# A recommendation tower with gathered embeddings: rows gathered in units of 32 samples, and eight table lookups on TensorE instead of seven

### What is the reference?

```python
e = jnp.stack([tbl_0[ids[:, 0]], ..., tbl_25[ids[:, 25]]], axis=1)      # 512 x 26 x 128
combined = jnp.concatenate([e, r_dense_x[:, None, :]], axis=1)
interact = jnp.einsum('bfd,bgd->bfg', combined, combined)
z = interact[:, _TRIU_I, _TRIU_J]                                     # 512 x 351
h = jnp.concatenate([z, r_dense_x], axis=1)
h = jnp.maximum(h @ W_top1 + b_top1, 0.0)                              # 479 -> 512
h = jnp.maximum(h @ W_top2 + b_top2, 0.0)                              # 512 -> 256
y = h @ W_top3
```

### What does the change do?

Two tables ("wide") are still gathered per tile. The other sixteen gathered tables are joined into one array, and one gather takes 32 samples of four tables; four such gathers make a unit of 32 samples, 72 gathers in all. The row number in the joined array is the id plus the first row of its table, added by VectorE after its first compare. A Gram unit waits for its own chunks only, and `ORDER` lists transposes ("turn"), Gram units and layers for all engines. An eighth table is looked up. The hot tables are padded to 1024 rows; VectorE compares against one spread copy of the ids in PSUM, ScalarE against a copy in SBUF that a broadcast DMA brings with each table. Looked-up vectors are moved two tables at a time. The dense rows come in already transposed. The layers' order and the banks of layer 1 differ.

```diff
@@ -38,16 +38,19 @@
 TABLES = 26
 VECTORS = TABLES + 1
 HOT_ROWS = 1000
-HOT = 7
+HOT = 8
 HOT_CHUNKS = 8
-HOT_P = HOT_ROWS // HOT_CHUNKS
 HOT_DVE = 5
 HOT_ACT = HOT_CHUNKS - HOT_DVE
 HOT_DVE_STEPS = ((0, 2), (2, HOT_DVE))
-GATHERED = TABLES - HOT
+HALF = HOT_CHUNKS // 2
+STREAMED = 16
+WIDE = TABLES - HOT - STREAMED
 DENSE = 0
-FIRST_HOT = 1 + GATHERED
-WARM_UP = (6, 5)
+FIRST_WIDE = 1
+FIRST_STREAMED = FIRST_WIDE + WIDE
+FIRST_HOT = FIRST_STREAMED + STREAMED
+WARM_UP = (8, 6)
 TILES = BATCH // P
 QUADS = 4
 ROWS = P // QUADS
@@ -63,15 +66,28 @@
 UNIT_BANKS = 2
 GPU = GPB * UNIT_BANKS
 UNITS = GROUPS // GPU
-CHUNK = BANK // P
-CHUNK_STARTS = (*range(0, FIRST_HOT - 2, CHUNK), FIRST_HOT - 2, FIRST_HOT)
-CHUNKS = len(CHUNK_STARTS) - 1
-EARLY = CHUNKS + 2
-TRANSPOSES = ((0, 1, 2, 4, 4, 4), (0, 1, 2, 4, 6, 6), (0, 1, 2, 3, 4, 6))
+UNIT = GPU * GROUP
+ALL_UNITS = BATCH // UNIT
+BLOCKS = P // UNIT
+PER_UNIT = STREAMED // BLOCKS
+PER_TILE = 1 + UNITS
+CHUNKS = TILES * PER_TILE
+EARLY = 6
+ORDER = (
+    ("gram", 0), ("turn", 6), ("gram", 1), ("gram", 2), ("turn", 7), ("gram", 3),
+    ("layer 1", 0), ("turn", 8), ("gram", 4), ("layer 2", 0), ("turn", 9), ("gram", 5), ("layer 3", 0),
+    ("turn", 10), ("gram", 6), ("turn", 11), ("gram", 7), ("turn", 12),
+    ("layer 1", 1), ("gram", 8), ("turn", 13), ("layer 2", 1), ("gram", 9), ("turn", 14), ("layer 3", 1),
+    ("gram", 10), ("turn", 15), ("gram", 11), ("turn", 16),
+    ("layer 1", 2), ("turn", 17), ("gram", 12), ("layer 2", 2), ("turn", 18), ("gram", 13), ("layer 3", 2),
+    ("gram", 14), ("turn", 19), ("gram", 15), ("layer 1", 3), ("layer 2", 3), ("layer 3", 3),
+)
 H1, H2 = 512, 256
 N1, N2 = H1 // P, H2 // P
-L2_ORDER = (0, 2, 1, 3)
+L1_DVE = ((0, 1), (0, 2))
+L1_ACT = ((2, 3), (1, 3))
+L2_ORDER = ((0, 1, 2, 3), (0, 2, 1, 3))
...
+        hot_ids_sb = sb("hot_ids_sb", [P, 4, BATCH], I32)
...
+        def chunk_of_unit(n):
+            return n // UNITS * PER_TILE + 1 + n % UNITS
         def move_chunk(copy, k):
-            t, c = divmod(k, CHUNKS)
-            s = chunk_slots(c)
-            src = ps_t[:, k % 2, 0:len(s) * P].rearrange("d (s b) -> d b s", b=P)
-            return copy(xt[:, t * P:(t + 1) * P, s.start:s.stop], src)
-        def move_hot(copy, i):
-            return copy(xt[:, :, FIRST_HOT + i], ps_m[:, i % 2, :])
+            t, u = divmod(k, PER_TILE)
+            if u == 0:
+                return copy(xt[:, t * P:(t + 1) * P, FIRST_WIDE:FIRST_STREAMED],
+                            ps_t[:, k % 2, 0:WIDE * P].rearrange("d (w s) -> d s w", s=P))
+            first = t * P + (u - 1) * UNIT
+            return copy(xt[:, first:first + UNIT, FIRST_STREAMED:FIRST_HOT],
+                        ps_t[:, k % 2, :].rearrange("d (f s) -> d s f", s=UNIT))
+        def pair_banks(p):
+            return ps_m if p % 2 == 0 else ps_g[:, 0]
+        def move_pair(copy, p):
+            first = FIRST_HOT + 2 * p
+            return copy(xt[:, :, first:first + 2], pair_banks(p).rearrange("d e s -> d s e"))
...
+        def l1_block(t, n):
+            if t == TILES - 1:
+                return ps_m[:, n, 0:P] if n < 2 else ps_g[:, 0, n - 2, 0:P]
+            return ps_m[:, n // 2, (n % 2) * P:(n % 2 + 1) * P]
...
             def load_table(i):
-                src = hot_tables[i].rearrange("(p c) d -> p (c d)", c=HOT_CHUNKS)
                 if i >= 2:
-                    sp.wait_ge(lo_ready, i - 1)
-                whole = HOT_P // 16 * 16
-                sp.dma_start(table[0:whole, i % 2, :], src[0:whole]).then_inc(table_landed[i % 2], 16)
-                sp.dma_start(table[whole:HOT_P, i % 2, :], src[whole:HOT_P]).then_inc(table_landed[i % 2], 16)
-            sp.dma_start(ids_sb[:], ids).then_inc(ids_landed, 16)
-            sp.dma_start(codes_sb[:], codes).then_inc(codes_landed, 16)
-            load_table(0)
+                    sp.wait_ge(lo_ready, 2 * (i - 1))
+                sp.dma_start(table[:, i % 2].rearrange("p h d -> p (h d)"), hot_tables[i]).then_inc(table_landed[i % 2], 16)
+                sp.dma_start(hot_ids_sb[:, i % 4, :], hot_ids[i:i + 1].broadcast_to([P, BATCH])).then_inc(table_landed[i % 2], 16)
+            sp.dma_start(wide_ids_sb[:], wide_ids).then_inc(wide_ids_landed, 16)
+            for half in range(2):
+                sp.dma_start(table[:, 0, half, :], hot_tables[0, :, half * HALF * D:(half + 1) * HALF * D]).then_inc(first_table_landed[half], 16)
+            sp.dma_start(streamed_ids_sb[:], streamed_ids).then_inc(streamed_ids_landed, 16)
             load_table(1)
-            sp.dma_start(rows[:, :, DENSE, :], r_dense_x.rearrange("(t p) d -> p t d", p=P)).then_inc(dense_landed, 16)
+            sp.dma_start(dense_sb[:], dense_t).then_inc(dense_landed, 16)
             for i in range(2, HOT):
                 load_table(i)
             sp.dma_start(second_sb[:], second).then_inc(second_landed, 16)
@@ -278,15 +314,21 @@
             pool.affine_select(out=ident[:], in_=ident[:], compare_op=ALU.not_equal, fill=1.0, base=0,
                                pattern=[[-1, P]], channel_multiplier=1).then_inc(ident_ready, 1)
             pool.memset(xt[:, 0:BATCH // 2, VECTORS:ROWS], 0.0).then_inc(pads_zeroed, 1)
-            pool.wait_ge(ids_landed, 16)
+            pool.wait_ge(wide_ids_landed, 16)
             for t in range(TILES):
-                for c in range(CHUNKS):
-                    for f in chunk_slots(c):
-                        if f != DENSE:
-                            pool.indirect_dma_start(
-                                out=rows[:, t, f, :], out_offset=None, in_=gathered_tables[f - 1],
-                                in_offset=bass.IndirectOffsetOnAxis(ap=ids_sb[:, t, f - 1:f], axis=0),
-                            ).then_inc(rows_landed[t][c], 16)
+                for w in range(WIDE):
+                    pool.indirect_dma_start(
+                        out=wide_rows[:, w, t, :], out_offset=None, in_=wide_tables[w],
+                        in_offset=bass.IndirectOffsetOnAxis(ap=wide_ids_sb[:, w, t:t + 1], axis=0),
+                    ).then_inc(wide_landed[t], 16)
+                if t == 0:
+                    pool.wait_ge(streamed_rows_ready, 1)
+                for n in range(t * UNITS, (t + 1) * UNITS):
+                    for k in range(PER_UNIT):
+                        pool.indirect_dma_start(
+                            out=rows[:, n, k, :], out_offset=None, in_=streamed_table,
+                            in_offset=bass.IndirectOffsetOnAxis(ap=streamed_rows_sb[:, n, k:k + 1], axis=0),
+                        ).then_inc(unit_landed[n], 16)
...
@@ -298,28 +340,111 @@
             def spread_ids(i):
-                for e in (1, 0):
-                    pe.matmul(ps_g[0:HOT_P, e, i % 2, :], select[:, i, :], hot_ids_r[:],
-                              start=True, stop=True).then_inc(ids_spread, 1)
+                if i >= 2:
+                    pe.wait_ge(hot_dve, 2 * (i - 1))
+                pe.matmul(ps_g[:, 1, i % 2, :], select[:, i, :], hot_ids_r[:], start=True, stop=True).then_inc(ids_spread, 1)
             def look_up(i):
-                pe.wait_ge(hi_ready, i + 1)
-                if i >= 2:
-                    pe.wait_ge(hot_xt_dve if i % 2 else hot_xt_act, i // 2)
-                for half in (hi, lo):
-                    if half is lo:
-                        pe.wait_ge(lo_ready, i + 1)
+                if i >= 4 and i % 2 == 0:
+                    pe.wait_ge(hot_xt_dve if i // 2 % 2 else hot_xt_act, i // 4)
+                for part in (hi, lo):
                     for c in range(HOT_CHUNKS):
-                        if half is hi and c == 0:
-                            pe.wait_ge(hot_dve, i * 2 + 1)
-                        if half is hi and c == HOT_DVE_STEPS[1][0]:
-                            pe.wait_ge(hot_dve, i * 2 + 2)
-                        if half is hi and c == HOT_DVE:
+                        half, at = divmod(c, HALF)
+                        if part is hi and c == 0:
+                            pe.wait_ge(hi_ready, 1 if i == 0 else i + 2)
+                        if part is hi and i == 0 and c == HALF:
+                            pe.wait_ge(hi_ready, 2)
+                        if part is hi and c == 0:
+                            pe.wait_ge(hot_dve, 2 * i + 1)
+                        if part is hi and c == HOT_DVE_STEPS[1][0]:
+                            pe.wait_ge(hot_dve, 2 * i + 2)
+                        if part is hi and c == HOT_DVE:
                             pe.wait_ge(hot_act, i + 1)
-                        last = pe.matmul(ps_m[:, i % 2, :], half[:, i % 2, c * D:(c + 1) * D], onehot[:, i % 2, c, :],
-                                         start=(half is hi and c == 0), stop=(half is lo and c == HOT_CHUNKS - 1))
+                        if part is lo and at == 0:
+                            pe.wait_ge(lo_ready, 2 * i + half + 1)
```

(202 more changed lines are left out.)

262 lines of the change are left out of this document (85 added, 177 removed).

### What did one profiled run look like?

One profiled execution on the slowest core, in us unless ns is written; L12 is line 12 of the kernel. 1 busy time (PEld: TensorE's weight loads), 2 busy tenths in 40 slices (PEclk: granted clock), 3 DMA queues, 4 the chain that ended last, 5 costly groups with the idle time before them and its releaser, 6 DMA issues.

```text
span 123.7 us, 2085 instructions
## 1 busy us (share of the span) xinstructions
PE 109.6 (89%) x724; PEld 96.5 (78%) x724; DVE 81.2 (66%) x198; ACT 78.2 (63%) x197; POOL 77.2 (62%) x83
## 2 busy tenths in 40 slices
PE   6999999959999994869999959999979988787993
PEld 6968878838777884849999949998968966787790
DVE  6499999999984289675209995125999202899411
ACT  4499999989992489371228992145894151898031
POOL 6888787887777878787878777777878750000000
PEclk9999999999999999855999996799999999999999
DMA  2976536347992212121212121111112120000000
GB/s 49 293 179 207 179 93 209 101 155 224 355 312 64 66 42 66 48 64 42 62 49 62 44 61 45 57 54 49 57 42 64 45 72 0 0 0 0 0 5 1
DMA packets 5731, 10.88 MB, mean 88 GB/s; under 512 B 2341, under 2 KB 3365, under 8 KB 5592
## 3 DMA queue, kind: packets, MB, share of 16 engines
q1 hardware_dynamic: 3274, 5.74, 15.5%
q0 software_dynamic: 2432, 4.99, 14.6%
q10 hardware_dynamic: 14, 0.01, 0.1%
HBM read 10.73 MB, written 0.00 MB: 87 GB/s over the span
## 4 chain that ended last, share of the span: by engine, by line
POOL 61%; issue 19%; DVE 8%; PE 7%; DMA 2%; POOLq 1%; ACT 0%; DVEq 0%
POOL rows L286 59%; DVE z L224 7%; DMA rows<-tbl_dram,ids_sb 2%; PE ps_m L398 2%; PE ps_g L381 2%; PE ps_m L425 1%; PE ps_g L398 1%; POOL xt L280 1%; POOLq L113 1%; PE ps_m L328 1%; DVE z L455 1%; PE ps_t L342 0%; ACT h L579 0%; DVE y L460 0%; POOL ident L278 0%
## 5 line engine op out<-in xcount | busy, mean ns | idle before, releaser
L286 POOL DMA_INDIRECT rows<-tbl_dram,ids_sb x76 | 75.1, 989 | 23.0 <-issue 22.9
L224 DVE COPY z<-ps_g 32x56 f32<-32x56 f32 x128 | 32.4, 253 | 14.0 <-PE ps_g L381 12.3
L224 ACT COPY z<-ps_g 32x56 f32<-32x56 f32 (+1 forms) x128 | 32.6, 255 | 10.6 <-PE ps_g L381 9.0
L381 PE MATMUL ps_g<-xt 128*123 128x112 f32 x256 | 31.1, 277 | 1.7 <-DVE z L224 1.4
L381 PEld LDWEIGHTS ps_g<-xt 128*123 128x123 f32 x256 | 29.3, 191 | 3.3 <-DVE z L224 2.0
L478 DVE TENSOR_TENSOR onehot<-ps_g,codes_sb 125x1024 fp32r<-125x1024 f32 (+1 forms) x14 | 20.2, 1480 | 1.7 <-PE ps_g L302 1.7
L342 PE MATMUL ps_t<-ident,rows 128*128 128x128 f32 x80 | 13.3, 285 | 7.9 <-DMA rows<-tbl_dram,ids_sb 7.9
L342 PEld LDWEIGHTS ps_t<-ident,rows 128*128 128x128 f32 x80 | 9.4, 145 | 10.9 <-DMA rows<-tbl_dram,ids_sb 10.1
L320 PE MATMUL ps_m<-onehot,hi 125*128 125x512 f32 x56 | 15.2, 411 | 0.0
L547 ACT ACTIVATE distance<-ps_g,codes_sb 125x512 f32<-125x512 f32 x21 | 13.1, 717 | 1.9 <-PE ps_g L302 1.8
L320 PE MATMUL ps_m<-onehot,lo 125*128 125x512 f32 x56 | 13.9, 390 | 0.0
(11 more groups left out here) (36 smaller groups left out, 87.9 us busy)
## 6 DMA issues: line engine op xcount, KB each, us to landing
table<-tbl_dram SPq DMA_DIRECT2D x7, 448.0 KB
rows<-tbl_dram,ids_sb POOLq DMA_INDIRECT x76, 2.5
w1p_sb<-w_pairs_dram SPq DMA_DIRECT2D x1, 1024.0 KB, 7.8
w_sb<-w_dram SPq DMA_DIRECT2D x1, 512.0 KB, 7.5
table<-tbl_dram SPq DMA_DIRECT2D x7, 52.0 KB
rows<-r_dense_x_dram SPq DMA_DIRECT2D x1, 256.0 KB, 5.5
w1d_sb<-w_dense_dram SPq DMA_DIRECT2D x1, 256.0 KB, 4.1
ids_sb<-ids_dram SPq DMA_DIRECT2D x1, 38.0 KB, 1.9
```

Of the source, the lines that this page charges most:

```text
L224: last = copy(dst, src)
L286: pool.indirect_dma_start(out=rows[:, t, f, :], out_offset=None, in_=gathered_tables[f - 1], in_offset=bass.IndirectOffsetOnAxis(ap=ids_sb ...
L381: last = pe.matmul(ps_g[0:GRAM_ROWS, n % 2, g // GPB, at:at + GROUP * COLS], vectors[:, b * ROWS:b * ROWS + GRAM_ROWS], xt[:, b:b + GROUP, ...
```

### How long did it take before?

| what | value |
|---|---|
| measured time, three runs | 125.18 us median (125.16 to 125.39) |
| the profiled execution, its own time | 125.55 us |
| its span | 123.7 us |
| granted clock of TensorE, mean | 0.959 |
| PE busy (matmuls) | 109.6 us, 89% |
| DVE, ACT, POOL busy | 81.2, 78.2, 77.2 us |
| gathers on POOL (L286) | 76, mean 989 ns, 0.30 us of issue between two |
| DVE and ACT busy from 17 to 23 us | 6.00 and 6.00 us |
| PE idle before the transposes (L342), for gathered rows | 7.9 us |
| share of the chain that ended last | POOL 61%, issue 19%, DVE 8%, PE 7% |

### Faster or slower?

Slower: a run takes 3.8% more time than it did.

The changed kernel takes 131.24 us (median of ten runs, 129.46 to 132.64) against 125.2 us (125.1 to 125.41) before: slower, by a ratio of 1.038 (95% interval 1.034 to 1.042). The profiled execution took 131.81 us with a span of 130.0.

The account below looks back on a forecast made before the run. The chain of lookups, Gram units and layers was to outlast the gathers' chain (113 us): 48 to the first Gram + 62 + 8.5 for layers = 118.5 span, plus 1.5 to measured time, plus 1 for stalls: 121.0 us, range 117.0 to 126.0.

Parts of the forecast that it names:

- the second chain: Lookups, then Gram units and layers on TensorE, VectorE and ScalarE: span of 118.5 us, against 113 by the gather chain alone.
- The first Gram unit near 48: Head of the kernel: eight lookups at 4.65 us end near 45, so the first Gram starts near 48, not 41.5.
- The piece on VectorE: After the last lookup: the last pair of looked-up vectors is moved in one copy of twice the 1.08 us.
- 62 us from the first Gram unit to the last copy of z: Middle of the kernel: 73.7 us before, less waits for rows and 5 us for hand-offs and clock, leaves 62.
- 6.6 us of waits for rows: Between first Gram unit and last copy of z: about 6.6 us were waits for rows, taken off the 73.7.
- 5 of hand-offs and clock: Same stretch: 5 us off for hand-offs the new order fills and the granted clock of 0.50 where TensorE idled (52 to 58).
- The term between span and measured time: At the end: measured time lies 1.5 us above the span of 118.5, giving 120.
- the 1 us that was added for stalls: Added to the 120 us total: 1 us for stalls of table loads.
- The way named for "slower": In the lookups: broadcast ids hold ScalarE up 1 us each, first Gram near 55, time 127 us; slower given 0.19.

### Why was the prediction wrong?

The prediction was 121 us, faster; the measured time is 131.2 us, slower.

**The main cause.** TensorE's stream of Gram units and layers, with the copies of z beside it, sets the end of the changed kernel, and the change starts it 10.2 us later (51.77 instead of 41.55) and lets it stall once near its end. That is more than the waits for gathered rows were worth.

| kernel | median, us | ratio to the kernel before |
|---|---|---|
| the changed kernel | 131.2 | 1.038 |
| last transpose moved ahead of Gram unit 14 | 129.3 | 1.027 |
| codes loaded early and pads zeroed late, as before | 128.6 | 1.022 |
| both of these | 126.5 | 1.002 |
| seven lookups instead of eight, with what that needs | 125.5 | 0.985 (two runs) |
| seven lookups and both | 120.6 | 0.961 |
| the kernel before, last tile's 19 gathers left out | 125.35 | 0.985 |

By these ratios the eighth lookup is the largest part: 5.2 us when the rest is already undone, about 6.6 when it is undone alone. The two misplacements cost 4.5 us together: the compare codes loaded late and the pads zeroed ahead of the first Gram unit (2.0 alone), and the last transpose named behind Gram unit 14 (1.4 alone). Each of these is uncertain by about 1 us. What is left of the change gains 3.9%, 4.9 us. It holds more than the gathers in units of 32 samples: the common order list, the moves in pairs, the padded tables and the spreading of the ids are in it too, and no run separates them.

**Which chain binds: right.** The prediction said that the last gathered rows would land near 99 and that the second chain (lookups, Gram units and layers on TensorE) would set the end. The last gather was over at 97.3, TensorE took its rows up at 112.7, and no wait of TensorE names rows. It also said that the second chain stood close behind the first before. With the last tile's 19 gathers left out of the kernel before, the time fell by only 1.9 us (ratio 0.985; the medians of all runs don't differ, 125.35 and 125.29), although the profile puts 61% of the chain on GpSimd. That share is one path among two that end nearly together; taking work off it is worth only its lead, so the eighth lookup saved four gathers and paid 5 to 7 us on the other path for them.

**The first Gram unit near 48: missed by 3.8 us.** The sum took eight lookups at the old pace of 4.65 us from the old start, to 45, and 3 us more for the hand-off. The hand-off did take 3.0 us (48.78 to 51.77). The miss is in the lookups: they began 0.8 us later (8.32 instead of 7.49), the first seven took 4.84 us each, and the eighth took 6.6. Three things were read over in the diff:

- The first compare waited for the codes until 6.95, where it started at 5.08 before. Their load is 8 KB, but it stands third on ScalarE's queue behind a broadcast of 256 KB, and beside two half tables on SyncE's queue; it took 5.2 us to land. The Trainium skill, "DMA: Bandwidth & Descriptors", section "Issuing engines are not separate DMA queues", says that DMAs started by any engine run on the same 16 DMA engines and interleave. The traces fit that: when the codes were moved to second place on SyncE's queue, they landed in 1.9 us and VectorE began at 5.50, but ScalarE then waited for its half table until 6.47, where it had started on it at 4.76 in the changed kernel. Whether the place in the queue or the sharing of the engines did this, no run separates. Of the 1.45 us won at the start, 0.63 were left at the last lookup.
- ScalarE does its moving of looked-up vectors in two pieces of 1.93 us, between the one-hot matrix of one lookup and the distances of the next; TensorE waited for `hi` after both of them (1.25 us at 24.5, 1.93 us at 44.6). ScalarE was busy 24.42 of the 24.71 us from 19.86 to 44.57, so there it is the engine with nothing to spare. The second wait fell on the eighth lookup. With seven lookups the two pieces took 1.06 and 1.08 us and TensorE's waits for `hi` 0.3 us instead of 3.6, so the eighth lookup's price holds this too. The piece on VectorE, forecast at 2.16 us, took 1.22.
- The memset of the pads, 1.12 us on VectorE, stood between the last move and the first Gram unit, which waited 2.8 us for it and the move. Without it the wait was 1.6 us. In the sum it is hidden, since the last move was shorter than forecast by nearly as much.

**62 us from the first Gram unit to the last copy of z: missed by 7.7 us, the larger miss.** It took 69.75. The step subtracted 6.6 us of waits for rows and 5 of hand-offs and clock from 73.7, of which only 3.9 came in all, and looked for no new waits. There was one that cost 3.9 us: 2.4 idle ahead of unit 15, the last Gram unit, because ScalarE serves the z of unit 14 before the last transposed rows, and 1.5 more since the unit ran at a clock of 0.55 (3.43 us instead of 1.94). With the transpose moved, the codes early and the pads late, and a granted clock of 1.00 from 50 us on, the stretch still took 64.5 us (50.29 to 114.8). So 2.5 us of the 5 put on hand-offs and clock weren't there even so, and the remaining 1.3 are other falls of the clock and small waits.

**The term between span and measured time.** It was put at 1.5 us; the profiled executions had 1.85 before (125.55 and 123.7) and 1.8 after (131.8 and 130.0). This explains 0.3 us. Together, 3.8 + 7.7 + 0.3, less the 1 us that was added for stalls, make the 10.8 us between 121 and the profiled 131.8.

**The way named for "slower" was the wrong one.** It put the danger in the broadcast ids, 1 us per lookup, and 127 us at the end if the first Gram unit started near 55. ScalarE waited for them once, for 0.52 us in the profile of the changed kernel. The first Gram unit started at 51.8, and yet the kernel took 131.2, because the stretch behind it was mis-sized by more than the head. The broadcast did harm in one place that wasn't named: the codes stood behind the first one.

**What stays open.** The codes and the pads are divided by the trace only (0.6 and 1.2 us of the 1.8 by which the first Gram unit came earlier), not by two runs. No run keeps eight lookups and moves ScalarE's pairs to other slots, so what part of the eighth lookup's 5 to 7 us is the slow moves isn't measured; the moves themselves were 0.87 us shorter each. Between the runs differences of about 1 us go with the granted clock.

### What carries over to other kernels?

The chain that ended last names one path; before work is traded from it to another engine, ask how far the second path ends behind it, and leave the named work out once to measure its lead. Here 61% of the chain was worth 1.9 us, and the lookup added to the other path cost 5 to 7. When several engines follow one common order list, go through it for each engine: an entry that is harmless for TensorE (a transpose behind a Gram unit) can put a 0.6 us copy behind 2 us of other copies. And look where a small load that the first instruction needs stands: here 8 KB of codes landed in 1.9 us ahead of the bulk loads and in 5.2 behind them, though the load that then came later took back more than half of the gain.

### What did the runs show of the hardware?

TensorE's clock after a short idle is not the same from run to run. After 2.4 us without work ahead of unit 15 it was granted 0.55 in the changed kernel and 0.52 with the codes early and the pads late, and 1.00 with seven lookups, where instead the clock had fallen after an equal wait ahead of the first Gram unit. With only the last transpose moved it was down after 1.80 us without work ahead of the last lookup, whose two groups of matmuls took 3.04 and 2.80 us instead of 2.36 and 2.01. Windows of the run with seven lookups, nothing else undone: the two idle stretches, each with what followed (us, busy PE, PEld, DVE, ACT, POOL, granted clock, DMA, GB/s):

```profile
43.00:45.80 2.80, 0.43 (x4) 0.19 (x2) 2.14 (x2) 1.43 (x2) 2.19 (x3) 1.00 0.25 64
45.80:49.00 3.20, 3.16 (x19) 3.19 (x20) 0.27 (x1) 0.27 (x1) 2.29 (x4) 0.64 0.16 41
106.80:109.10 2.30, 0.00 (x0) 0.00 (x0) 2.08 (x9) 2.14 (x8) 0.00 (x0) 1.00 0.00 0
109.10:111.00 1.90, 1.86 (x17) 1.90 (x18) 0.00 (x0) 0.00 (x0) 0.00 (x0) 1.00 0.00 0
```

A value of 0.5 is the lower of the two levels, 1.2 GHz against 2.4 GHz; values between are stretches that hold both. The Trainium skill, "TensorE: Matmul & The Clock Gate", Part 1, knows the same two levels and says, of the rise at a kernel's start, that where it falls varies between runs of one kernel. The traces show such a variation for the falls in mid-kernel too. The spread of the changed kernel, 129.5 to 132.6 us, goes with mean clocks from 0.987 down to 0.948; the kernel before took 125.1 to 125.4 beside it and 124.8 to 127.0 in the later comparisons, with mean clocks of 0.972 and 0.959.

ScalarE's time for moving a pair of looked-up vectors went with the slots that it was written to. The two kernels' moves have the same shape (128x1024, two neighbouring floats of `xt` at a time) and the same source banks. With eight lookups they went to slots 19 and 20, and 23 and 24, of each sample's 32 floats and took 1.94 and 1.93 us; with seven they went to slots 20 and 21, and 24 and 25, and took 1.06 and 1.08, about as long as one vector alone (128x512, 1.04 to 1.19 before). VectorE took 1.22 us for a pair at slots 21 and 22 and also at 22 and 23, against 1.07 to 1.10 for one vector before; it never wrote to the slots at which ScalarE was slow, so the runs don't tell whether it would be slow there too. What it is about these slots that costs time was not tried.
